# An expert stage whose tail loads move from SyncE's queue to ScalarE's

## What was changed

The load of a block's tail leaves SyncE's queue, which keeps the loads of the rows. ScalarE issues the tail of block i in its step i, after the activation that makes the high part of block i+1 and ahead of the two Gelu activations of block i. The tail waits for the same event as before, the output of block i-2. SyncE's loop runs over the blocks alone, one step less.

```diff
                 def step(i, s, half):
                     top_row = E * REGION
-                    if exists(i):
-                        first = sp.value_load(from_row[0:1, bass.ds(i, 1)], min_val=0, max_val=top_row)
-                        sp.wait_ge(rows_t.sem, rows_t.at(i - 2))
-                        sp.dma_start(xin[s], sorted_x[bass.ds(first, BLK), 0:C].rearrange("(s p) c -> p s c", p=P)
-                                     ).then_inc(rows_in[s].sem, 16)
-                    if exists(i - 1):
-                        last = sp.value_load(from_row[0:1, bass.ds(i - 1, 1)], min_val=0, max_val=top_row)
-                        sp.wait_ge(y_sb.sem, y_sb.at(i - 3))
-                        sp.dma_start(xg[1 - s], sorted_x[bass.ds(last, BLK), C:ROW].rearrange("(s p) c -> p s c", p=P)
-                                     ).then_inc(tail_in[1 - s].sem, 16)
-
-                block_steps(sp, step, 0, BLOCKS + 1)
+                    first = sp.value_load(from_row[0:1, bass.ds(i, 1)], min_val=0, max_val=top_row)
+                    sp.wait_ge(rows_t.sem, rows_t.at(i - 2))
+                    sp.dma_start(xin[s], sorted_x[bass.ds(first, BLK), 0:C].rearrange("(s p) c -> p s c", p=P)
+                                 ).then_inc(rows_in[s].sem, 16)
+
+                block_steps(sp, step, 0, BLOCKS)
 
             @block.scalar
@@
                     if exists(i):
+                        last = act.value_load(from_row[0:1, bass.ds(i, 1)], min_val=0, max_val=E * REGION)
+                        act.wait_ge(y_sb.sem, y_sb.at(i - 2))
+                        act.dma_start(xg[s], sorted_x[bass.ds(last, BLK), C:ROW].rearrange("(s p) c -> p s c", p=P)
+                                      ).then_inc(tail_in[s].sem, 16)
                         for n in range(2):
                             act.wait_ge(hid_ok.sem, hid_ok.at(i, n + 1))
```

## What the kernel has to compute

```python
# E = 8 experts, K = 2, C = 256, F = 512, xf: 8192 tokens x 256
probs = softmax(rn @ gate_w.T)
rw, sel = top_k(probs, K)
comb = sum(one_hot(sel, E) * rw[..., None], axis=1)
h = gelu(einsum('nc,efc->enf', xf, w1), approximate=False)
y = einsum('enf,ecf->enc', h, w2)
out = einsum('enc,ne->nc', y, comb)
x = x + gb * out
```

## The kernel as it stood

| | |
|---|---|
| median of three runs | 1079.84 us (1078.27 to 1089.48) |
| profiled execution, its own time | 1080.71 us |
| span of the profile | 1079.0 us |
| mean granted TensorE clock | 0.916 |
| PE busy, 0 to 570 us | 447.17 us |
| PE busy, 700 to 800 us (expert stage) | 93.75 us |
| DVE, ACT, POOL busy, 700 to 800 us | 65.41, 28.06, 49.21 us |
| granted clock, DMA share, 700 to 800 us | 1.00, 0.67 |
| load of a block's rows, 256 KB | 3.2 us from issue to landing (median) |

### One profiled run, no edit

How to read it: one execution, slowest core, us unless ns; L and a number is a source line. 1 busy time by engine, 2 the same in 40 slices (tenths; PEclk the granted TensorE clock), 3 DMA queues, 4 the chain that set the end, 5 groups by cost and what they waited for, 6 DMA issues and landing times. The chain is left out here.

```text
span 1079.0 us, 24333 instructions
## 1 busy us (share of the span) xinstructions
PE 873.9 (81%) x6272; PEld 625.3 (58%) x6273; DVE 736.6 (68%) x2256; ACT 402.7 (37%) x704; POOL 555.6 (51%) x445
## 2 busy tenths in 40 slices
PE   5789798897787888888721499999999999999994
PEld 3345454554454545544421377777777777777783
DVE  4578877888877777787854266666666666666662
ACT  3365454663545644546410122222222222222220
POOL 1024656567555577656665054554445545544454
PEclk9799988998988988989855699999999999999997
DMA  4212344443545434444465566666666666766663
GB/s 137 86 54 65 91 150 152 144 148 113 138 141 153 148 131 130 150 122 134 151 176 200 194 119 120 126 127 124 118 118 128 129 124 120 126 128 125 117 126 50
DMA packets 107374, 138.43 MB, mean 128 GB/s; under 512 B 9920, under 2 KB 92352, under 8 KB 107344
## 3 DMA queue, kind: packets, MB, share of 16 engines
q1 hardware_dynamic: 76656, 85.64, 31.0%
q0 software_dynamic: 30688, 52.45, 21.6%
HBM read 72.15 MB, written 65.90 MB: 128 GB/s over the span
## 5 line engine op out<-in xcount | busy, mean ns | idle before, releaser
L1106 POOL DMA_INDIRECT out_x<-arena x142 | 225.1, 1585 | 254.1 <-DVE arena L1204 96.9
L1236 PE MATMUL bank<-arena,WEH 128*128 128x256 f16 x568 | 155.8, 274 | 16.3 <-issue 16.3
L1252 PE MATMUL bank<-WEH,arena 128*128 x568 | 155.2, 273 | 6.3 <-issue 5.9
L1238 PE MATMUL bank<-arena,WEL 128*128 128x256 f16 x568 | 155.5, 274 | 0.0
L1237 PE MATMUL bank<-arena,WEH 128*128 128x256 f16 x568 | 155.5, 274 | 0.0
L1254 PE MATMUL bank<-WEH,arena 128*128 x568 | 154.8, 273 | 0.0
L1253 PE MATMUL bank<-WEL,arena 128*128 x568 | 154.8, 272 | 0.0
L567 POOL DMA_INDIRECT sorted_x<-arena x128 | 128.1, 1001 | 49.7 <-issue 38.5
L939 PE MATMUL bank<-arena,WFH 128*128 128x512 f16 x256 | 102.2, 399 | 37.0 <-DVE arena L818 37.0
L1149 ACT ACTIVATE arena<-bank 128x512 f32<-128x512 f32 x142 | 84.8, 597 | 124.8 <-PE bank L1238 124.8
L1190 DVE TENSOR_SCALAR arena<-arena 128x512 f16<-128x512 f32 x142 | 67.3, 474 | 89.1 <-ACT arena L1149 88.4
(11 more groups left out here) (185 smaller groups left out, 1938.1 us busy)
## 6 DMA issues: line engine op xcount, KB each, us to landing
arena<-sorted_x SPq DMA_DIRECT2D x71, 260.0 KB
arena<-sorted_x SPq DMA_DIRECT2D x71, 256.0 KB, 3.2
X<-in_x SPq DMA_DIRECT2D x16, 512.0 KB, 10.3
arena<-in_w SPq DMA_DIRECT2D x16, 512.0 KB, 3.3
out_x<-X SPq DMA_DIRECT2D x16, 512.0 KB, 5.2
arena<-mod_rows SPq DMA_DIRECT2D x16, 512.0 KB, 10.1
sorted_x<-arena SPq DMA_DIRECT2D x9, 516.0 KB, 6.3
arena<-mod_rows SPq DMA_DIRECT2D x16, 256.0 KB, 4.3
```

The source lines that it names most:

```text
L1106: pool.indirect_dma_start(out, bass.IndirectOffsetOnAxis(ap=index[s][:, t:t + 1], axis=0), yo[s][:, t], None, compute_op=ALU.add).then_inc ...
L1236: nc.tensor.matmul(dst, WEH[:, cols], xh[s][:, m], start=m == 0, stop=False)
L1238: last = nc.tensor.matmul(dst, WEL[:, cols], xh[s][:, m], start=False, stop=m == M - 1)
L1252: nc.tensor.matmul(dst, gh[r][:, f, tok], WEH[:, cols], start=f == 0, stop=False)
```

## A guess before measuring

TensorE was taken to set the expert stage's pace, with gaps from rows queued behind the tail on SyncE. Gaps of 15.6 + 4.5 = 20 us, three quarters taken: 1080 - 15 = 1065 us, range 1051 to 1080.

## Measured

The edit saved 4.3% of the run time.

The changed kernel takes 1034.06 us, median of four runs (1032.78 to 1035.75), against 1079.05 us for the kernel before beside it. The ratio is 0.957, with an interval of 0.954 to 0.961: 45 us less. The forecast was 1065 us, range 1051 to 1080.

What follows compares the result with a forecast made beforehand.

Steps and rivals of the forecast that it cites:

- Where the kernel is bound, and by what: Expert stage: TensorE sets the pace; rows landing just in time hold its sequencer, exposing the register load as a 0.51 us gap.
- The size of the gaps: TensorE idle, 640 to 1070 us: 15.6 us before first hidden matmuls plus 4.5 before transposes, at most 20 us back.
- A quarter taken off for the turn of the loop: TensorE's gaps in the expert stage: some is probably the loop's turn, so three quarters of 20 us, 15 us, come back.
- ScalarE's part: Added register load, wait and issue before ScalarE's Gelu: Gelu slips little, tail lands some 1.5 us later, still ahead of its reader.
- GpSimd's scatter as a limit: GpSimd already waits 2.26 us for its previous scatter to land; a faster TensorE may run into it.

## Looking back

### Why the forecast had the cause right and the size wrong

The main cause of the 45 us: in the kernel before, the load of a block's rows stood on SyncE's queue behind the load of a tail, which waits for VectorE's output of an earlier block. So in every second block the rows went out 3.4 us ahead of the transposes that read them, with a landing of 3.2 us (median). The change takes them from behind that wait, and they go out 10.6 us ahead. With both loads left on SyncE's queue, the rows ahead of the tail and VectorE's Gelu splits freed from the wait for a scatter, the rows went out some 8.3 us ahead and the kernel took 1033.1 us, as the change did (1034.1 us); with the move on VectorE alone it took 1080.6 us. In the kernel before the rows went out 1.5 or 1.7 us after that output. With the change in place but the rows held again until 0.8 us after it, the kernel took 1050.5 us, and 1106.4 us (one run) at 1.9 us. It is the time at which the rows go out that counts, not the second queue.

Step by step:

- **Where the kernel is bound, and by what.** Right. The forecast said that TensorE sets the pace, that its gaps come from rows landing just in time, and that the register load behind the transposes shows as a gap because of it. With TensorE's two register loads moved ahead of the wait, and no DMA moved, the kernel before fell to 1050.5 us, and the 15.6 and 5.6 us of "issue" gaps went to 0.2 us.

- **The size of the gaps.** Wrong; this is the step that failed. The forecast summed the idle times of two gaps, 15.6 + 4.5 = 20 us, and called it the most that could come back. First, it left out the third gap, ahead of the output matmuls, 5.6 us in the same view. Second, idle time on TensorE is counted from the end of a matmul, and matmuls overlap there: one is shown 0.27 us long while the next starts 0.11 us after it, so each gap hides 0.16 us of its delay. The gap ahead of the transposes, 0.10 us from end to start in the block looked at, was not listed at all. The starts give the loss: 0.26 us ahead of the transposes, 0.74 ahead of the first hidden and 0.36 ahead of the first output matmul, 1.36 us in a turn of two blocks, of which the idle times show 0.70. Over 33 turns that is 45 us, which is what came back. The Trainium skill, "Perfetto Trace Analysis", section "Tensor Engine Instruction (MATMUL, LD_WEIGHTS)", says that the end of such an instruction is computed and its start is that of the data prefetch. The trace fits that, with matmuls shown 0.27 us long whose starts are 0.11 us apart. The spacing of starts could be had before the result: 820 matmuls in 100 us is 0.122 us each against 0.109 in an unbroken run.

- **A quarter taken off for the turn of the loop.** Wrong. The forecast counted on 15 of the 20 us, as part of a gap that comes once in two blocks might be the turn of the loop. The turn costs TensorE nothing that can be seen: after the change it runs 918 matmuls in 100 us, 0.109 us each, the spacing of an unbroken run, with the loop as it was. The gaps came once in two blocks because in the other block the rows went out 4.3 us ahead of the transposes (802.32 to 806.58) and landed in time, not because of the branch.

- **ScalarE's part.** Right in its result. The forecast said that the register load and the issue ahead of the Gelu would hardly delay it, and that the tail would land 1.5 us later, still in time. The tail went out 0.5 us after the output it waits for (782.71, output ended 782.21), against 0.2 us before, so 0.3 us later and not 1.5. The Gelu that follows started at 783.27. With ScalarE issuing nothing the kernel took 1033.1 us, so its issue costs next to nothing.

- **GpSimd's scatter as a limit.** The forecast named GpSimd's wait for its previous scatter as a limit that a faster TensorE may run into. It did not bind in the changed kernel, but it is near. With the rows put ahead of the tail on one queue and nothing else changed, TensorE no longer waited for rows, and the time was 1086.1 us: VectorE stood 149 us at the landing of scatters, with the Gelu splits behind that wait, and TensorE 35.5 us at the splits. The changed kernel has 53 us of the same waits of VectorE, up to 3.9 us long, and its TensorE absorbs them. With VectorE's splits put ahead of that wait, on one queue, the waits fell to 0.3 us and the time to 1033.1 us. Why the changed kernel stays clear of the slow cycle, with the splits still behind the wait, and the one-queue kernel falls into it was not isolated.

### What to carry to other kernels

On TensorE, take what a gap costs from the starts of matmuls, or from how many run in a stretch, not from the idle column: small gaps between overlapping instructions show at half their price or not at all. A load that should be early must not share an in-order issue queue with one that waits for a late event, unless it stands ahead of it; and register loads that a step needs belong ahead of its semaphore wait. When one loop is relaxed, look at which wait stands in front of the critical work on the next engine: here the order of VectorE's step decided whether the gain was kept.

### What the runs showed of the hardware

- In a step of TensorE two register loads lie behind a semaphore wait for the rows. Where that wait ended just in time, 0.74 us were lost by the starts at the first load and 0.36 us at the second. Both gaps went away when the two loads moved ahead of the wait, and also when the rows came early.
- Two more register loads on SyncE held the rows 1.1 us longer (1.93 us after the output against 0.83), about 0.55 us each.
- The indirect scatter takes 1.56 us on GpSimd, and 3.42 us for 24 of 113 in the run with the rows ahead of the tail on one queue; none was that long in the kernel before. In the timeline such a scatter starts at 788.48 and VectorE's splits at 788.50. The Trainium skill, "SBUF — State Buffer", section "SBUF: two separate sides", says that VectorE and GpSimd share a pair of ports as an exclusive lock, and that GpSimd can't write the descriptors of its DMA while VectorE runs an operation in a 2-port mode. The coincidence would fit that rule; no run here varied it alone, and no view shows in which mode the splits ran.
